# Attention's values product once per group of four heads, its totals from a column of ones, its inputs loaded by half batches

### What is the reference?

```
scores = einsum('bhqd,bhkd->bhqk', qh, kh) / 16
scores = clip(scores, -1e4, 1e4) * exp(-1e-4 * |i - j|)
attn   = softmax(scores, axis=-1)
out    = einsum('bhqk,bhkd->bhqd', attn, vh)     # then the heads side by side
x      = x + out @ Wo + experts(xn)
```

### Which lines change?

The order of units in a group is now head by head. A mix waits for all 16 turned blocks of its group and takes 512 moving columns for each head and k. The values get a 17th column of ones per head, so that the same product gives each query's total as a 17th row. ScalarE copies numerators and totals to SBUF, TensorE spreads the total row over the 32 rows of each strip with a 0/1 matrix (`pick`), and VectorE takes the reciprocal of the 128x512 result and multiplies. The exponential no longer returns totals. The stacked parts of q and k are loaded in half batches of eight heads into three buffers, the first ahead of `wo`; the result is added in place and stored from `res`. The distance matrix is made in four turns of one buffer.

```diff
-    SCORE, CLIP, FADE, EXP, MIX = 12, 10, 8, 3, 4
-    NCL, NP, NPT = 12, 6, 8
+    SCORE, CLIP, FADE, EXP = 12, 10, 8, 3
+    NCL, NP, HEADS_T, NQK = 10, 6, 6, 3
+    HALF = AH // 2
+    PER_H = PER_B // 2
+    MIX, NUM, SPREAD, DIVIDE, OUT = 17, 21, 23, 24, 26
+    LAST = N + 40
     TERMS = 3
 
     def place(n):
         b, r = divmod(n, PER_B)
         g, r = divmod(r, PER_G)
-        t, j = divmod(r, QUAD)
-        return b, g, t, j
+        j, t = divmod(r, CPB)
+        return b, g, j, t
...
+                def load(hb):
+                    b, half = divmod(hb, 2)
+                    if hb >= NQK:
+
+                        sp.wait_ge(scored, (hb - NQK + 1) * PER_H // 2)
+                    for j, (qa, kb) in enumerate(PAIRS):
+                        for dst, src, part in ((qs, qp_d, qa), (ks, kp_d, kb)):
+                            sp.dma_start(dst[HW * j:HW * (j + 1), hb % NQK],
+                                         src[b, part].rearrange("(h e) t -> e h t", e=HW)[:, half * HALF:(half + 1) * HALF, :]
+                                         ).then_inc(stacked[hb % NQK], 16)
...
-                def mix(q, k):
+                def mix(of, k):
+
+                    b, g = divmod(of, GROUPS)
                     if k == 0:
-                        pe.wait_ge(pT_ready, (q + 1) * QUAD)
-                        if t == 0 and of >= 2:
-
-                            pe.wait_ge(oT_ready, of - 1)
+                        pe.wait_ge(pT_ready, (of + 1) * PER_G)
+                        if of >= 2:
+
+                            pe.wait_ge(num_ready, of - 1)
...
                     for j in range(QUAD):
-                        at = (b * CPB + k) * D + (g * QUAD + j) * HW
-                        mm = nc.tensor.matmul(psO[of % 2][STRIP * j:STRIP * (j + 1), t * P:(t + 1) * P],
-                                              v_flat[:, at:at + STRIP], pT[:, (q * QUAD + j) % NPT, k],
+                        at = ((b * CPB + k) * AH + g * QUAD + j) * (HW + 1)
+                        mm = nc.tensor.matmul(psO[of % 2][STRIP * j:STRIP * (j + 1), :],
+                                              v_flat[:, at:at + STRIP], pT[:, (of * QUAD + j) % HEADS_T, k],
                                               start=(k == 0), stop=(k == CPB - 1))
...
-                def spread_out(g):
-                    pe.wait_ge(inv_ready, g + 1)
-                    drained(pe, "spread", g)
-                    for t in range(CPB):
-                        mm = nc.tensor.matmul(bank_of("spread", g)[:, t * P:(t + 1) * P],
-                                              wide_inv[:, g % 2, t * QUAD:(t + 1) * QUAD].rearrange("p j e -> p (j e)"), C.ident[:],
-                                              start=True, stop=True)
-                    mm.then_inc(spread_made, 1)
+                def spread_out(of):
+                    pe.wait_ge(num_ready, of + 1)
+                    drained(pe, "spread", of)
+                    nc.tensor.matmul(bank_of("spread", of)[:], pick[:].rearrange("p j e -> p (j e)"), num[:, of % 2],
+                                     start=True, stop=True).then_inc(spread_made, 1)
...
-                    nc.scalar.activation(prob[:, n % NP], scores[:, n % NCL], ACT.Exp, bias=shift[:, q % 2, j:j + 1],
-                                         accum_out=total[:, g % 2, t, j:j + 1]).then_inc(exped, 1)
+                    nc.scalar.activation(prob[:, n % NP], scores[:, n % NCL], ACT.Exp, bias=shift[:, h % 2, t:t + 1]).then_inc(exped, 1)
...
+                def copy_heads(of):
+                    act.wait_ge(mixed, of + 1)
+                    if of >= 2:
+
+                        act.wait_ge(oT_ready, of - 1)
+                    nc.scalar.copy(num[:, of % 2], psO[of % 2][:]).then_inc(num_ready, 1)
...
-                def reciprocals(g):
-                    dve.wait_ge(exped, (g + 1) * PER_G)
-                    if g:
-                        dve.wait_ge(inv_ready, g)
-                    v.reciprocal(inv[:], total[:, g % 2].rearrange("p t j -> p (t j)")).then_inc(inverted, 1)
-
-                def widen(g):
-                    dve.wait_ge(inverted, g + 1)
-                    if g >= 2:
-
-                        dve.wait_ge(spread_made, g - 1)
-                    v.tensor_copy(wide_inv[:, g % 2], inv[:].unsqueeze(2).to_broadcast([P, CPB * QUAD, STRIP])).then_inc(inv_ready, 1)
-
-                def normalise_heads(g):
-                    dve.wait_ge(mixed, (g + 1) * CPB)
-                    dve.wait_ge(spread_ready, g + 1)
-                    if g % GROUPS == 0 and g:
-
-                        dve.wait_ge(out_done, g // GROUPS * CPB)
-                    v.tensor_tensor(oT[:, g % GROUPS], psO[g % 2][:], spread[:, g % 2], ALU.mult).then_inc(oT_ready, 1)
+                def normalise_heads(of):
+                    dve.wait_ge(spread_made, of + 1)
+                    if of % GROUPS == 0 and of:
+
+                        dve.wait_ge(out_done, of // GROUPS * CPB)
+                    v.reciprocal(oT[:, of % GROUPS], bank_of("spread", of)[:]).then_inc(inverted, 1)
+                    dve.wait_ge(inverted, of + 1)
+                    v.tensor_tensor(oT[:, of % GROUPS], num[:, of % 2], oT[:, of % GROUPS], ALU.mult).then_inc(oT_ready, 1)
```

More of the change, by code:

```diff
@@ L1635, in keep_v @@
                     act.wait_ge(v_done, b * 2 + g + 1)
-                    nc.scalar.copy(v_all[:, bass.ds(b * CPB + 2 * g, 2), :], psV[:]).then_inc(v_ready, 1)
+                    nc.scalar.copy(v_all[:, bass.ds(b * CPB + 2 * g, 2), :, 0:HW],
+                                   psV[:].rearrange("p t (h e) -> p t h e", h=AH)).then_inc(v_ready, 1)
                 def step(b, slot, new, old):
@@ L1716, in attend @@
     N = BATCH * PER_B
-    NG = BATCH * GROUPS
-    SCORE, CLIP, FADE, EXP, MIX = 12, 10, 8, 3, 4
-    NCL, NP, NPT = 12, 6, 8
+    SCORE, CLIP, FADE, EXP = 12, 10, 8, 3
[4 more added lines that the diff above has]
+    LAST = N + 40
     TERMS = 3
@@ L1724, in place, with group_at, rows_at @@
         g, r = divmod(r, PER_G)
-        t, j = divmod(r, QUAD)
-        return b, g, t, j
+        j, t = divmod(r, CPB)
+        return b, g, j, t
+    def group_at(n, offset):
+        of, r = divmod(n - offset, PER_G)
+        return of if r == 0 and 0 <= of < BATCH * GROUPS else None
+    def rows_at(n, offset):
+        b, r = divmod(n - (GROUPS - 1) * PER_G - offset, PER_B)
+        return (b, r // 2) if 0 <= b < BATCH and r in (0, 2, 4, 6) else None
     def shared_uses():
         uses = {}
-        for n in range(-SCORE, N + PER_G + 24):
+        for n in range(-SCORE, LAST):
             if 0 <= n < N:
                 uses["turn", n] = len(uses)
[L1734 to L1738, removed]
+            if group_at(n, SPREAD) is not None:
+                uses["spread", group_at(n, SPREAD)] = len(uses)
+            if rows_at(n, OUT):
+                b, t = rows_at(n, OUT)
+                uses["out", b * CPB + t] = len(uses)
         return uses
@@ L1742, in attend @@
         wo = s.sb("wo", [P, GROUPS, D])
+        pick = s.sb("pick", [P, QUAD, STRIP])
         decay = s.sb("decay", [P, CPB, SEQ])
-        dist_i = s.sb("dist_i", [P, CPB, SEQ], I32)
-        qs = s.sb("qs", [P, 2, AH, SEQ], BF16)
-        ks = s.sb("ks", [P, 2, AH, SEQ], BF16)
+        dist_i = s.sb("dist_i", [P, SEQ], I32)
+        qs = s.sb("qs", [P, NQK, HALF, SEQ], BF16)
+        ks = s.sb("ks", [P, NQK, HALF, SEQ], BF16)
         scores = s.sb("scores", [P, NCL, SEQ])
-        top = s.sb("top", [P, 2, QUAD])
-        shift = s.sb("shift", [P, 2, QUAD])
+        top = s.sb("top", [P, 2, CPB])
+        shift = s.sb("shift", [P, 2, CPB])
         prob = s.sb("prob", [P, NP, SEQ])
[L1751 to L1755, removed]
+        pT = s.sb("pT", [P, HEADS_T, CPB, SEQ])
+        num = s.sb("num", [P, 2, SEQ])
         oT = s.sb("oT", [P, GROUPS, SEQ])
@@ L1759, in attend @@
         got = s.sb("got", [P, 2, CPB, D])
-        out = s.sb("out", [P, CPB, D])
         psS = [s.psum(f"psS{j}", [P, 2, SEQ]) for j in range(2)]
@@ L1764, in attend @@
         cleared_wo = s.sem("cleared_wo")
+        picked = s.sem("picked")
         wo_in = s.sem("wo_in")
@@ L1769, in attend @@
         decay_ready = s.sem("decay_ready")
-        stacked = [s.sem(f"stacked{j}") for j in range(2)]
+        stacked = [s.sem(f"stacked{j}") for j in range(NQK)]
         res_in = s.sem("res_in")
@@ L1784, in attend @@
         mixed = s.sem("mixed")
+        num_ready = s.sem("num_ready")
+        spread_made = s.sem("spread_made")
         inverted = s.sem("inverted")
-        inv_ready = s.sem("inv_ready")
-        spread_made = s.sem("spread_made")
-        spread_ready = s.sem("spread_ready")
         oT_ready = s.sem("oT_ready")
@@ L1795, in attend @@
         use_at = {u: k for k, u in use_of.items()}
-        ends = {"turn": pT_ready, "spread": spread_ready, "out": out_ready}
+        ends = {"turn": pT_ready, "spread": inverted, "out": out_ready}
         def bank_of(kind, i):
```

(158 more changed lines are left out.)

### What does the profiler show before the change?

The page is one execution under the profiler, slowest core; times in us unless marked ns, Lnnn a source line. Parts: engine busy times, 40 slices in busy tenths (PEclk is TensorE's granted clock), DMA queues, the critical chain, the costliest instruction groups (busy, mean ns, idle before and its releaser), DMA issues. The chain is left out here.

```text
span 2630.6 us, 39787 instructions
## 1 busy us (share of the span) xinstructions
PE 2153.8 (82%) x12977; PEld 1367.8 (52%) x13103; DVE 1460.2 (56%) x2786; ACT 1105.3 (42%) x2366; POOL 736.1 (28%) x579
## 2 busy tenths in 40 slices
PE   4299999999999699999436969990898898899888
PEld 4155655665565466666332436660455555555555
DVE  3465665665666321121343420002999989989986
ACT  1134234334424111111001431110888788788776
POOL 1282552553355220000426400003212303312310
PEclk9999999999999899999558989995899999999999
DMA  4410000000000360100664442219425724734700
GB/s 160 176 56 24 7 17 24 16 8 24 22 2 16 136 244 28 32 28 26 204 242 138 126 143 96 96 56 127 58 45 60 100 46 49 89 49 42 89 26 9
DMA packets 142623, 192.98 MB, mean 73 GB/s; under 512 B 14228, under 2 KB 118780, under 8 KB 141984
## 3 DMA queue, kind: packets, MB, share of 16 engines
q1 hardware_dynamic: 126384, 149.88, 26.1%
q0 software_dynamic: 16112, 41.47, 5.0%
HBM read 124.42 MB, written 67.90 MB: 73 GB/s over the span
## 5 line engine op out<-in xcount | busy, mean ns | idle before, releaser
L1960 ACT ACTIVATE att_prob<-att_scores,att_shift 128x512 f32<-128x512 f32 x512 | 378.3, 739 | 99.1 <-DVE att_shift L2015 99.0
L2007 DVE CUSTOM_DVE_ANT_0 att_scores<-att_scores,att_decay 128x512 f32<-128x512 f32 x512 | 389.8, 788 | 0.0
L1894 PE MATMUL att_psT<-ident,att_prob 128*128 128x128 f32 x2048 | 344.9, 293 | 39.7 <-ACT att_spread L1975 27.7
L1998 DVE TENSOR_SCALAR att_scores<-att_psS 128x1024 f32<-128x1024 f32 x256 | 311.2, 1216 | 53.2 <-PE att_psS L1884 51.6
L1968 ACT COPY att_pT<-att_psT 128x512 f32<-128x512 f32 x512 | 300.9, 588 | 83.6 <-PE att_psT L1894 77.9
L1894 PEld LDWEIGHTS att_psT<-ident,att_prob 128*128 128x128 f32 x2048 | 227.5, 145 | 139.2 <-issue 95.3
L1910 PE MATMUL att_psO<-att_pT,v_all 128*32 128x128 f32 x4096 | 225.4, 292 | 12.1 <-issue 10.8
L1884 PE MATMUL att_psS<-att_ks,att_qs 128*128 128x512 bf16 x387 | 133.4, 402 | 88.6 <-DMA att_ks<-k_parts 52.3
L984 ACT ACTIVATE mamba_L<-mamba_psS 128x512 f32<-128x512 f32 x128 | 76.4, 597 | 305.5 <-PE mamba_psS L844 305.5
L1862 POOL TENSOR_TENSOR att_got<-att_got,weight 128x1024 f32<-128x1024 f32 x16 | 33.9, 2136 | 547.7 <-DMA att_xn<-xn 547.7
L1284 PE MATMUL ffn_psH<-ffn_w,ffn_xT 128*128 x312 | 146.6, 614 | 40.6 <-ACT ffn_xT L1331 28.5
(11 more groups left out here) (250 smaller groups left out, 3909.8 us busy)
## 6 DMA issues: line engine op xcount, KB each, us to landing
ffn_w<-in_w POOLq DMA_DIRECT2D x16, 1024.0 KB, 7.3
att_qs<-q_parts SPq DMA_DIRECT2D x64, 256.0 KB, 19.7
att_ks<-k_parts SPq DMA_DIRECT2D x64, 256.0 KB, 20.2
xn_all<-norm_xn SPq DMA_DIRECT2D x16, 512.0 KB, 3.0
xnT<-norm_xT SPq DMA_DIRECT2D x16, 512.0 KB, 3.2
ffn_w<-in_inter SPq DMA_DIRECT2D x7, 1024.0 KB, 7.6
ffn_w<-in_outer SPq DMA_DIRECT2D x7, 1024.0 KB, 10.7
q_parts<-proj_parts SPq DMA_DIRECT2D x8, 768.0 KB, 3.8
```

The costliest lines, as they stand in the source:

```text
L1894: mm = nc.tensor.transpose(ps[:, k * P:(k + 1) * P], prob[:, n % NP, k * P:(k + 1) * P], C.ident[:])
L1960: nc.scalar.activation(prob[:, n % NP], scores[:, n % NCL], ACT.Exp, bias=shift[:, q % 2, j:j + 1], accum_out=total[:, g % 2, t, j:j + 1]) ...
L1998: v.tensor_scalar(scores[:, at:at + 2], psS[p % 2][:], -CLAMP, CLAMP, ALU.max, ALU.min).then_inc(clipped, 1)
L2007: v.tensor_tensor_reduce(scores[:, n % NCL], scores[:, n % NCL], decay[:, t], 1.0, -2.0 * CLAMP, ALU.mult, ALU.max, top[:, q % 2, j:j + 1] ...
```

### How long did it take before?

| | before |
|---|---|
| time, median of 3 runs | 2636.86 us (2634.95 to 2638.04) |
| profiled execution | 2632.36 us, span 2630.6 us |
| busy in the span: TensorE, its weight loads | 82%, 52% |
| busy: VectorE, ScalarE, GpSimd | 56%, 42%, 28% |
| attention's first load issued, last result | 1784.4 us, about 2626 us |

### What did the forecast say?

VectorE and TensorE were both taken to set attention's pace: added VectorE time is paid, TensorE savings are not paid out. 2637 + 92 (VectorE) - 8 (waits) - 18 (start) + 4 (tail) = 2707 us, range 2670 to 2735.

### Did it help?

Run time went up by 2.2%.

The changed kernel takes 2693.07 us (median of 8 runs, 2687.92 to 2697.43) against 2634.66 us (8 runs, 2626.02 to 2642.36). The ratio is 1.0221, 95% interval 1.0205 to 1.0237: slower by 2.2%, about 58 us.

The account below looks back on a forecast made before the run.

Parts of the forecast that it names:

- VectorE's term: Attention: a 128x512 reciprocal (3.35 us) replaces a small reciprocal and widening copy, about +2.9 us per group, +92 us over 32.
- the waits at the output projection: VectorE's waits beside the output projection, 43 us before; TensorE has no slack to give back there, 8 us credited.
- TensorE can't hide it: Attention: the mix streams as many columns as before, 7 us per group, so TensorE cannot hide VectorE's added time.
- the other side of the forecast: Attention: reciprocal no dearer than a multiply, four 512-column strips side by side, about 2605 us; chance of faster 0.07.
- The held bank: Attention: the bank of the spread totals is held until the reciprocal ends, stopping the second turn after it for 3.35 us.
- Start and tail: Start: half the bytes ahead of the first score, -18 us; tail: last mix in one piece, then a long reciprocal, +4.
- The granted clock: TensorE's clock in attention, 1.00 while kept busy, might fall in the new stops; part of the range's upper end, 2735 us.

### Why was the prediction right?

The prediction was 2707 us in a range of 2670 to 2735, with 0.91 on slower; 2693.07 us was measured.

**Main cause.** VectorE set the pace of attention, and the change gave it a reciprocal of 128x512 per group of four heads in place of one of 128x16 and a copy. That reciprocal takes 3.35 us against 0.69 us for a copy or a multiply of the same size. With it replaced by a copy, all else of the change kept (the division is then left out), the kernel took 2605.95 us, 1.0% less than the kernel before; put alone into the kernel before, in place of the copy that widens, it cost 3.2% (2713.28 us). Both ways it is worth 84 us, give or take 8. The rest of the change is worth about 26 us of gain, nearly all of it at the start of attention, and the sum is the 58 us that were lost.

**VectorE's term, right in its mechanism, and in part lucky in its sum.** The prediction took the duration from the one reciprocal of that shape elsewhere in the old trace (3352 ns) and it came out at 3351. It forecast 92 us more over 32 groups, less 8 us of waits that would shrink, so 84. The loop, from the first clip of scores to the last, grew by 81.5 us. But the parts are other ones. VectorE's busy time in the loop grew by 76.8 us only; 30 of the 32 new reciprocals fall in it, and two behind the last clip. Its idle time did not shrink by 8 us but grew by 4.7: the waits at the output projection, which the forecast had in mind, did shrink (42.8 to 31.0 us), and new waits for the exponential, 20.2 us, which it had not, came in their place. The two errors nearly cancel.

**"TensorE can't hide it", right, for a reason given only in part.** The prediction said that both engines set the pace, and charged the mix 7 us of TensorE per group, as before. By its row it fell to 4.4 us (140.0 us over 32 groups), since four strips of 512 columns ran side by side. That term was mis-sized, and it did not matter, because only VectorE was full: it was busy 19.85 us of 20 before and 19.96 after. With the reciprocal out of the way and the same cheaper mix, a steady group took 20.64 us against 20.40 before, no less, and the whole loop 6 us less (771.3 to 765.4), which it gained beside the output projection (27.5 to 25.8 us in one group of four). There the other side of the forecast can be read as well: it had 2605 us for a reciprocal as cheap as a multiply, and the kernel with the copy took 2605.95. That it is so near is luck in part, since 23 of those 27 us of attention are the start, where 18 were forecast.

**The held bank, real and small.** The prediction had TensorE stop for the 3.35 us of the reciprocal at the second turn behind it. It did, for 2.9 us each time: 89.0 us in 31 stops. With the bank released at once, and the reciprocal still on VectorE, the kernel took 2683.56 us, still 2.0% above the kernel before. TensorE's waits for the clip went from 42.3 to 95.3 us there: what it no longer waits for at the bank it mostly waits for at the next thing that VectorE makes. The 89 us of stops were worth 5 us by the ratios and 9.5 by the medians.

**Start and tail, mis-sized both.** Half batches were to bring 18 us at the start and brought 23.6: the first score waited 28.7 us in place of 52.3. The tail was to cost 4 us and cost 10.2. There the last mixes, the copy and the reciprocal follow one another with nothing beside them, and two reciprocals, not one, fall behind the last clip. In the version with a copy for the reciprocal the tail costs 2.0. Of the 8.2 us between the two versions, 5.3 are the two reciprocals' own time over a copy's, 2 x (3.351 - 0.685). Another 2.7 are the last output projection: behind the wait for the reciprocal it took 9.87 us at a granted clock of 0.72, and in the copy version 7.17 us at 1.00.

**The sum.** Its parts by the two traces are +81.5 - 23.6 + 10.2 = +68.1 us in attention, where 70 were forecast (92 - 8 - 18 + 4). The medians moved by 58 us, ten less, mostly because the traced execution of the changed kernel was 5 us above its median and that of the kernel before 2 below. The forecast of 2707 was 14 us too high: 12 by the change (70 against 58) and 2 by the time it started from (2637 against 2634.66).

**Not settled.** The changed kernel shows 20.2 us of waits of VectorE for the exponential, where the old one had next to none. With the copy for the reciprocal 13.3 us of them stayed. Ten buffers for scores in place of twelve in the kernel before cost nothing (ratio 0.9999), so they come from the new order of work with these buffers or from the order alone. Which of the two was not tried.

The granted clock, which the forecast named as a danger, fell: it was 0.91 from 1900 to 1920 us, a steady stretch, and 1.00 in the same stretch with the copy; with the bank free it was 0.91 as well. In one stop of TensorE it read 0.99, and 0.67 in the 5 us behind. VectorE was busy for all of those 5 us, so a slower TensorE cost nothing in them. With the bank free the clock fell too (0.69 from 2202 to 2207 us), and that group still took 23.29 us, just the copy version's 20.63 and the reciprocal's own 2.66. At the end of attention the clock did cost, the 2.7 us of the last projection. Beside the output projections its share was not separated.

The Trainium skill says in "VectorE: DVE Perf Modes", section "First, the fixed hardware budget", that the reciprocal is an iterative divide with a repeat count of 8. It gives no time for it. In these rows the reciprocal's time grows by 6.3 ns per element from 16 to 512 elements, (3351 - 244) / 496, and that of a two-input operation by 1.0 ns from 256 to 512 elements, (685 - 424) / 256: about six times as much. Whether the repeat count is the reason, no run here shows.

### What carries over to other kernels?

Price an operation by its kind and the elements that each lane gets, not by how many instructions or passes it saves: a division of 16 numbers per lane moved behind a broadcast became one of 512, and cost 84 us while it removed a short reciprocal and one copy per group. Divide while the totals are narrow, and widen the quotients. In the layout of the change that was no longer open: the totals come out of the product as a row, 512 to a lane already before they are spread, so by its price per element a reciprocal ahead of the spread would be as long (argued, not tried). Before a saving on one engine is counted, look at which engine is full in that stage; with the mixes' row 85 us shorter and only a copy in the reciprocal's place, the loop came out 6 us shorter.

### What did the runs show of the hardware?

Four f32 products with 32 stationary columns each, in strips of their own, with 512 moving columns, went by in 1.0 us: 8 records that begin at 1912.24 us, and the next work 1.00 us behind. One f32 product of 128 stationary columns and 512 moving ones took 1.10 us. So four strips cost about what one full product costs. With 128 moving columns four strips took 0.36 us to the start of the next work, where full products took 0.25 us each (four of them from 2205.83 us, the next work at 2206.82). The granted clock was 1.00 in all of these stretches. Longer moves made the strips 1.4 times cheaper per column (4 x 0.36 against 1.0):

```profile
1912.24 1.06 PE L1934 MATMUL att_psO<-att_pT,v_all 128*32 128x512 f32 x8
1913.24 0.66 PE L1919 MATMUL att_psT<-ident,att_prob 128*128 128x128 f32 x4
```
```profile
2210.61 0.43 PE L1910 MATMUL att_psO<-att_pT,v_all 128*32 128x128 f32 x8
2210.97 0.66 PE L1894 MATMUL att_psT<-ident,att_prob 128*128 128x128 f32 x4
```

(The first fence is of the changed kernel, the second of the kernel before.) The Trainium skill gives 2.38 times for three column strips of 32 and 512 moving columns ("TensorE: Matmul & The Clock Gate", section "Why this matters for your kernels"). No trace here has a strip alone. If one takes as long as the full product, 1.10 us, these traces have four strips at about four times; that is an estimate.

The reciprocal's time did not depend on where its operand lay: 3351 ns from PSUM, 3347 ns from SBUF (with the reciprocal taken of the numerators).

TensorE's granted clock read 1.00 or 0.99 up to and through a stop of 2.65 us and 0.67 in the 5 us behind it (changed kernel, 1899 to 1908 us). The same work took longer for it: the last output projection (32 records) 7.17 us at 1.00 and 9.87 us at 0.72, at the end of the copy version and of the changed kernel. VectorE's clip took 1217 ns on average in both kernels.
